# A copy moved in front of the exponential, and the order of the maxima's score blocks, in an attention and expert layer

### Which function is being tuned?

```python
x = x + attention(layernorm(x))        # x: (4, 1024, 256), 16 heads of 16
x = x + experts(layernorm(x))          # 8 experts, 256 -> 1024 -> 256

def attention(x):
    q, k, v = proj(q_w), proj(k_w), proj(v_w)
    scores = einsum('bhid,bhjd->bhij', q, k) / 4 - distance * slope[head]
    scores = where(j <= i, scores, -inf)
    attn = softmax(scores, axis=-1)
    return einsum('bhij,bhjd->bhid', attn, v) @ o_w

def experts(x):
    e = argmax(x @ centroids.T)        # one expert per token
    alpha = sigmoid(x . centroids[e])
    h = relu(xln @ w1[e] + b1[e])      # xln: layernorm(x) * ln_g[e] + ln_b[e]
    return alpha * (h @ w2[e] + b2[e])
```

### What was edited?

It has two parts. On ScalarE, the copy of the turned output comes ahead of both exponentials of its step, where it stood between them. The twelve blocks of maxima are dealt anew over the steps: the last block of half 0 now comes in step 6, where it came in step 3. GpSimd's split of half 0's maxima moves from step 4 to the end of step 7, and their turning and copy from steps 6 and 7 to steps 8 and 9, all by HALF_DONE, which is 7 with the new order.

```diff
--- before.py
+++ after.py
@@ -57,8 +57,9 @@
 NS = len(STEPS)
 
 
-CHUNKS = [(3, 0), (1, 0), (2, 0), (0, 0),
-          (6, 1), (5, 1), (7, 0), (7, 1), (6, 0), (5, 0), (4, 0), (4, 1)]
+CHUNKS = [(2, 0), (0, 0), (4, 0), (1, 0), (6, 1), (5, 1),
+          (3, 0), (7, 1), (5, 0), (6, 0), (7, 0), (4, 1)]
+HALF_DONE = 1 + max(s for s, (t, c) in enumerate(CHUNKS) if t < TC)
 
 
 def first_col(s):
@@ -106,7 +107,7 @@
                 yield "out", n - 1, 1
             if s == 5 and three is not None:
                 yield "rank", three, 0
-            if s == 6 and not is_last:
+            if s == HALF_DONE + 1 and not is_last:
                 yield "maxima", n + 1, 0
             if s in (7, 9) and one is not None:
                 yield "at", one, s // 8
@@ -659,7 +660,7 @@
                 v = nm[:, 0]
                 r = nm[:, 1]
                 if half == 0:
-                    pool.wait_ge(max_s, 48 * n + 16)
+                    pool.wait_ge(max_s, 48 * n + 4 * HALF_DONE)
                 else:
                     pool.wait_ge(comb_s, n + 1)
                 after(pool, mt_ready, k)
@@ -774,8 +775,6 @@
                         group_values(n + 1, (u + 1) % UNROLL)
                     if s == 3 and three is not None:
                         count_experts(three)
-                    if s == 4 and not is_last:
-                        maxima_parts(n + 1, 0)
                     if two is not None:
                         if s == 4:
                             deviations(two)
@@ -798,6 +797,8 @@
                             put_ids(three, (0, 1))
                         if s in (8, 9):
                             put_ids(three, (s - 6,))
+                    if s == HALF_DONE and not is_last:
+                        maxima_parts(n + 1, 0)
                 if not is_last:
                     maxima_parts(n + 1, 1)
 
@@ -930,7 +931,7 @@
                         copy_mt(n, 1)
                     if s == 6 and three is not None:
                         copy_rank(three)
-                    if s == 7 and n + 1 < NG:
+                    if s == HALF_DONE + 2 and n + 1 < NG:
                         copy_mt(n + 1, 0)
                     if s in (8, 10) and one is not None:
                         copy_at(one, s // 10)
@@ -938,17 +939,16 @@
                         copy_yt(two, s - 10)
                     if s == NS - 1 and n == NG - 1:
                         copy_at(CH - 2, 0)
+                    if s == OUT_AT[1] and n > 0:
+                        copy_turned(n - 1, 1)
+                    if s == OUT_AT[0]:
+                        copy_turned(n, 0)
                     for p in range(2):
                         act.wait_ge(st_ready, 24 * n + 2 * s + p + 1)
                         if p == 0:
                             after(act, pv_s, 12 * n + s - 2)
                         act.activation(probs[s % 3][:, 2 * p:2 * p + 2, c:], ps[:, 2 * p:2 * p + 2, c:],
                                        ACT.Exp).then_inc(exp_s, 1)
-                        if p == 0:
-                            if s == OUT_AT[1] and n > 0:
-                                copy_turned(n - 1, 1)
-                            if s == OUT_AT[0]:
-                                copy_turned(n, 0)
                     if s == 1 and n > 0:
                         copy_o(n - 1, 1)
                     if s == 5:
@@ -1411,7 +1411,7 @@
             for s in range(3, NS):
                 for h in range(HG):
                     score_chunk(0, 0, s, h)
-                if s == 6:
+                if s == HALF_DONE + 1:
                     turn_maxima(0, 0)
 
             def turn_attention(j, c):
```

### What does the profiler show before the change?

One profiled execution on the slowest core, in us unless ns is written; L12 is line 12 of the kernel. 1 busy time (PEld: TensorE's weight loads), 2 busy tenths in 40 slices (PEclk: granted clock), 3 DMA queues, 4 the chain that ended last, 5 costly groups with the idle time before them and its releaser, 6 DMA issues.

```text
span 1093.3 us, 18554 instructions
## 1 busy us (share of the span) xinstructions
PE 958.1 (88%) x5336; PEld 508.2 (46%) x5337; DVE 669.9 (61%) x2083; ACT 458.2 (42%) x845; POOL 427.1 (39%) x712
## 2 busy tenths in 40 slices
PE   5989899999999899899898999610999999999995
PEld 3555333333434443344343433510576676767663
DVE  4476888888787777777877871520344444444442
ACT  2434166666656466655665657100222222222221
POOL 4444222333265474554654747541122223222221
PEclk9989699999999999999999999755999999999998
DMA  6764644443246509436476038893011111111100
GB/s 208 153 229 142 110 61 60 61 53 56 34 60 93 84 3 117 61 54 67 60 97 79 18 46 325 274 139 61 16 52 43 49 37 51 46 38 43 39 23 0
DMA packets 80551, 88.56 MB, mean 81 GB/s; under 512 B 22443, under 2 KB 64798, under 8 KB 80290
## 3 DMA queue, kind: packets, MB, share of 16 engines
q1 hardware_dynamic: 74468, 75.10, 37.7%
q0 software_dynamic: 6016, 12.63, 4.0%
HBM read 63.80 MB, written 26.25 MB: 82 GB/s over the span
## 4 chain that ended last, share of the span: by engine, by line
PE 73%; DVE 10%; DMA 6%; issue 4%; ACT 2%; POOL 2%; SPq 1%; POOLq 0%; DVEq 0%; ACTq 0%
PE ps L1572 13%; PE ps L1590 12%; PE ps L1396 12%; PE ps L1324 11%; PE ps L1377 8%; PE ps L1272 7%; DVE ps L1039 4%; PE ps L1336 4%; DMA packed_tokens<-arena 4%; DVE mx L1042 3%; PE ps L1435 2%; PE ps L1353 2%; DMA arena<-in_L_attn_x_dram 1%; ACT turned L900 1%; PE ps L1456 1%
## 5 line engine op out<-in xcount | busy, mean ns | idle before, releaser
L945 ACT ACTIVATE arena<-ps 128x1024 f32<-128x1024 f32 (+3 forms) x384 | 298.0, 813 | 160.9 <-PE ps L1377 160.1
L1039 DVE CUSTOM_DVE_ANT_0 ps<-ps,maskF 128x512 f32<-128x512 f32 (+3 forms) x512 | 243.0, 512 | 81.2 <-PE ps L1324 71.4
L1324 PE MATMUL ps<-arena 99*128 99x512 bf16 (+3 forms) x768 | 234.8, 341 | 43.3 <-ACT turned L900 16.6
L1377 PE MATMUL ps<-arena 102*128 102x512 bf16 (+3 forms) x768 | 190.8, 330 | 2.1 <-ACT arena L945 1.2
L1324 PEld LDWEIGHTS ps<-arena 99*128 99x128 bf16 x768 | 73.7, 97 | 247.0 <-DVE mx L1039 86.2
L1042 DVE TENSOR_REDUCE mx<-ps 128x1 f32<-128x512 f32 x256 | 165.4, 686 | 30.7 <-PE ps L1324 29.4
L1396 PE MATMUL ps<-arena 128*32 128x512 f32 (+3 forms) x1536 | 164.2, 500 | 0.0
L1272 PE MATMUL ps<-identF,arena 128*128 128x128 f32 x710 | 105.4, 279 | 62.8 <-DMA arena<-packed_tokens,ids_g 40.3
L756 POOL TENSOR_SCALAR_AFFINE_SELECT arena<-arena 128x512 f32<-128x512 f32 x128 | 81.4, 636 | 201.4 <-ACT arena L945 200.9
L1590 PE MATMUL ps<-arena 128*128 x624 | 147.3, 379 | 1.0 <-ACT arena L992 1.0
L1572 PE MATMUL ps<-arena 128*128 x312 | 142.9, 601 | 1.5 <-DVE arena L1229 1.5
(11 more groups left out here) (116 smaller groups left out, 865.0 us busy)
## 6 DMA issues: line engine op xcount, KB each, us to landing
arena<-qk_parts SPq DMA_DIRECT2D x192, 128.0 KB
arena<-in_L_ffn_w_dram SPq DMA_DIRECT2D x16, 1024.0 KB, 13.6
qk_parts<-arena SPq DMA_DIRECT2D x32, 384.0 KB, 2.5
packed_tokens<-arena SPq DMA_DIRECT2D x8, 1026.0 KB, 18.0
arena<-in_L_attn_x_dram SPq DMA_DIRECT2D x16, 512.0 KB, 5.3
arena<-mrows SPq DMA_DIRECT2D x96, 4.0 KB, 1.7
b2r<-in_L_ffn_b_dram SPq DMA_DIRECT2D x1, 1024.0 KB
ids_g<-expert_lists SPq DMA_DIRECT2D x39, 0.5 KB, 2.0
```

Source lines behind the costliest of these rows:

```text
L945: act.activation(probs[s % 3][:, 2 * p:2 * p + 2, c:], ps[:, 2 * p:2 * p + 2, c:], ACT.Exp).then_inc(exp_s, 1)
L1039: dve.tensor_tensor_reduce(src, src, maskF[:, HALF - w:], 1.0, LOW, ALU.add, ALU.max, dst).then_inc(max_s, 1)
L1324: pe.matmul(ps[:, score_bank(n, s, h), 0:chunk_cols(s)], q_aug[u][0:KS, t // 4, h, (t % 4) * P:(t % 4 + 1) * P], k_aug[u][0:KS, h, c * HAL ...
L1377: mm = pe.matmul(ps[:, h, c:], k_aug[u][0:KE, h, kt * P:(kt + 1) * P], q_aug[u][0:KE, half, h, c:], start=True, stop=not (s in DIAG and st ...
```

### What were the times without the change?

| | |
|---|---|
| median of 3 runs | 1097.96 us (1095.67 to 1103.89) |
| profiled execution: its time, its span | 1095.09 us, 1093.3 us |
| TensorE matmuls busy | 958.1 us (88%) |
| TensorE weight loads busy | 508.2 us (46%) |
| VectorE busy | 669.9 us (61%) |
| ScalarE busy | 458.2 us (42%) |
| GpSimd busy | 427.1 us (39%) |
| mean granted TensorE clock | 0.947 |
| 160 to 290 us: TensorE, VectorE, ScalarE busy | 120.77, 108.94, 84.11 us |
| 420 to 550 us: TensorE, VectorE, ScalarE busy | 119.36, 99.60, 74.48 us |

### Faster or slower?

The kernel now needs 0.53% more time.

The changed kernel takes 1109.43 us (median of 20 runs), beside 1101.47 us for the kernel before in the same comparison (20 runs): a ratio of 1.0053, with a 95% interval of 1.0027 to 1.0079. It is slower by half a per cent, where 1.3% less was forecast. (Three disturbed executions of the changed kernel count in its median and not in the ratio.) The profiled execution took 1107.07 us.

What follows compares the result with a forecast made beforehand. In the attention loop TensorE was taken as nearly always busy, with VectorE close behind. From 1098 us, 13 us for the copy and 1 us for the new deal came off: 1084 us, range 1073 to 1094.

Steps and rivals of the forecast that it cites:

- 13 us won by the copy: Attention loop: copy ahead of the exponential removes nearly all of TensorE's 16.6 us of waits; 13 us after VectorE's share.
- 1 us by the new deal: Step 0 loses a masked block (0.716 us) that met the residual TensorE waited for (8.7 us); step 2 gets a full block.
- nothing lost by the later maxima: Half 0's maxima leave GpSimd three steps later, still ahead of the next group; no time was charged for it.
- the fifth assumed: Share of the copy's 16.6 us taken as lost, coming back as TensorE waits for a maximum from VectorE; leaves 13 us.
- The other side: Heavier step 2 and later maxima in step 7: VectorE or GpSimd releases TensorE last, 21 us back; slower by over 1%: 0.07.

### Why was the prediction wrong?

The forecast was 1084 us: 13 us won by the copy, 1 us by the new deal, and nothing lost by the later maxima. Measured were a ratio of 1.0053 and 1109.43 us, outside the range of 1073 to 1094 us.

**The main cause.** The changed kernel is slower because half 0's maxima leave too late: at the start of five groups TensorE waits for their rows, 13.8 us in all, and the copy's gain is lost. Half 0's maxima are turned in step 8 where they were turned in step 6, so their rows leave by DMA two steps nearer to the next group's step 0, which needs them. In five of the 16 groups the last of their semaphore increments comes 10.6 to 15.5 us after the copy began, where it comes after 3.2 to 3.8 us otherwise. In the kernel before, one such group copied the maxima at 349.58 us, had the last increment at 364.05 us and began the next group's scores at 365.96 us: 1.9 us to spare. The two ends of that stretch in the timelines of the kernel before, the copy and the scores:

```profile
349.58 0.26 ACT L887 COPY mrows<-ps 48x128 bf16<-48x128 bf16 x1 [0.63 <-PE ps L1368]
...
365.96 0.60 PE L1377 MATMUL ps<-arena 102*128 102x512 bf16 x2
```

In the changed kernel the copy was at 345.30 us and the last increment at 360.82 us, and the scores began at 360.87 us, behind a wait of 5.7 us. With only this lateness put into the kernel before, it took 1108.45 us beside 1093.12 us (ratio 1.0103, interval 1.005 to 1.0155); with two blocks of the changed kernel exchanged, so that the maxima leave in step 6 again, it took 1078.18 us beside 1095.7 us (0.9835, interval 0.9809 to 0.9861).

**The step that failed.** "The first half's maxima leave GpSimd three steps later, still ahead of the next group." They did leave GpSimd in time. But the prediction followed them only as far as GpSimd, and put the DMA behind it at nothing. The median landing of that DMA is 1.7 us on the profile's page, and its delay in five of 16 groups is not in a median. The rows before held no wait for it, because a slack of 16 us hid 14.5 us. An operation that nobody waits for shows in no view of waits, and how much slack it has must be read before it is moved.

**What holds the rows back.** GpSimd's scatters of token numbers to HBM, in steps 7 to 9 of the same groups. With them moved to the next group, the landing fell to 3.2 to 3.7 us in the five groups, although the 1 MB store was still issued 2.2 to 2.7 us after the copy, and rose to 7.2 to 10.2 us in the four groups between, which now had the scatters; with the store taken out and the scatters left in place, it stayed at 10.1 to 15.4 us. That the time comes back once the rows land early was not shown so: in the kernel with the scatters moved, GpSimd was late in the groups that now have them, TensorE waited 19.7 us for its split of the maxima, and the kernel took 1114.7 us beside 1094.35 us.

**The copy.** That it fits in front of the exponential, that nearly all of TensorE's 16.6 us of waits for it leave the path, and that the exponential is hardly later, all came true: no wait for the copy is left with the change, and in the group looked at the exponential began 0.03 us after its scores were done. Its term was too small: with the copy moved and nothing else, the kernel took 1075.89 us beside 1093.12 us (0.9808, interval 0.9754 to 0.9861), 17 us and not 13. Why the gain is larger than all of the 16.6 us isn't shown. TensorE's waits for VectorE rose from 22.1 to 25.3 us, about the fifth assumed, though one wait of 4.1 us makes more than the whole rise.

**The deal.** The same twelve blocks in another order were to bring 1 us. TensorE's waits for the residuals, which it was to shorten, went only from 8.7 to 8.0 us in the changed kernel. With the maxima leaving on time, the kernel with the new deal is at 0.9835 and the one with the old at 0.9808, and their intervals overlap; with the maxima late and the copy in its old place, 1.0114 and 1.0103. No effect of the order alone is shown. With both copy and lateness in, the old order gave 0.9995 and the new one 1.0053; that difference isn't explained.

**Why the loss is larger than the waits.** The waits for the maxima's rows are 13.8 us in the changed kernel (10.9 and 2.9), yet the profiled execution was 26.7 us longer than that of the kernel with only the copy moved (1107.07 against 1080.34 us; 24.1 us of it between the copies of half 1's maxima, 529.9 against 505.8 us). After the longest wait the granted clock was 0.50 and 0.56 for 10 us. In the attention groups half-speed stretches add up to 51.2 us, against 13.6 us with the copy alone; at half speed that is worth up to (51.2 - 13.6) / 2 = 18.8 us. Of the eight stretches behind the 51.2 us, four (27.3 us) began in or behind a wait for these rows; the other four (23.9 us) did not, so this part isn't shown to come from the waits. Gain and loss don't add up either: the copy alone gives 1.9% and lateness alone costs 1.0%, but lateness costs 1.9% once the copy is in. With the copy in front the waits at step 0 were 12.6 us, without it 5.9 us: faster steps leave the same DMA less time.

**The other side.** The way to a slower kernel that the prediction named was VectorE or GpSimd as the last to release TensorE, 1106 us. The time came out near it, the mechanism did not: TensorE's waits for VectorE's maxima came to 12.5 us where they were 13.4 us, and its matmuls show no wait for GpSimd's split (its weight loads for turning the maxima waited for the split 9 times, 1.8 us in all, where it was 3 times and 0.7 us).

### What carries over to other kernels?

Before a producer is moved later, find out when its last consumer needs it and when each step of the chain really ends, DMA completion included, for every iteration and not by the median: here 14.5 us of landing hid in a slack of 16 us. A small DMA that runs beside scattered writes to HBM is to be given the time of the slowest case, which was 15.5 us here where the usual one was 3.2 us. And when two changes come together, run each alone: the copy alone was worth 1.9%, and the later maxima lost it.

### What did the runs show of the hardware?

A DMA's data and its completion can lie far apart. In the changed kernel's group that copied its maxima at 345.30 us, the rows went out as three DMAs of 4 KB. Their 48 packets of 256 bytes had all run by 348.6 us, at 18 to 58 ns each, and the semaphore's increments came in one by one until 360.8 us. GpSimd's four scatters of 128 numbers each had been issued from 339.63 to 348.65 us; the timeline of GpSimd in the kernel after shows the last two, one beside the rows' issue (345.58 to 347.43 us) and one behind it:

```profile
345.60 1.05 POOL L737 DMA_INDIRECT expert_lists<-tok_id,slot  x1 [0.16 <-issue]
...
348.65 0.99 POOL L737 DMA_INDIRECT expert_lists<-tok_id,slot  x1 [0.16 <-issue]
```

Their own increments came until 365.8 us, 17 us after the last issue. The Trainium skill (DMA: Bandwidth & Descriptors, Queues, rings and completion order) states that an increment lands only after every earlier write of that DMA engine, across its queues. By that rule the increments of a 4 KB transfer wait for the scatters' small writes, though those were issued by another engine. The trace agrees: the delay followed the scatters (3.2 to 3.7 us without them, 10.1 to 15.4 us with them and without the store). That an increment waited for one given write was not looked at.

With the 1 MB store moved ahead of the next group's load, 16 us before the rows, their last increments came 10.1 to 19.3 us after the copy, TensorE waited 31.1 us for them, and the kernel took 1120.56 us beside 1093.12 us. Why the store costs there and not behind them wasn't followed.

The granted clock fell behind waits, and at times without one. In the kernel after, from 400 to 405 us:

```profile
400.00:405.00 5.00, 5.00 (x23) 1.94 (x22) 1.80 (x7) 2.23 (x3) 1.75 (x7) 0.51 0.01 2
```

TensorE was busy throughout, and its longest wait in the 3 us before was 0.17 us; it had begun the small matmuls of the affinities (fp32, 8 columns) at 398.5 us. All four half-speed stretches of the changed kernel that have no wait for the rows ahead of them began 1.6 to 2.2 us after these matmuls did (at 321.6, 400.1, 478.6 and 625.4 us, behind 319.5, 398.5, 476.4 and 623.7 us), and the one stretch that the kernel before has from 150 to 680 us began 2.4 us after them (at 476.5 us, for 3.4 us). But these matmuls stand in five groups in either kernel, and the clock fell at them four times after the change and once before. What made it fall more often is open.
